# First stage of an attention and feed-forward layer re-ordered, and seven of eight transposes of P handed from TensorE to DMA

### What does this kernel compute?

```python
xn   = _layernorm(x)                                   # x: (4, 2048, 4096)
q    = (xn @ Wq).reshape(B, S, 32, 128)                # 32 heads
k, v = split(xn @ Wkv)                                 # one K and one V for all heads
scores = einsum('bqhd,bkd->bhqk', q, k) * scale + slopes[:, None, None] * rel   # ALiBi
probs  = softmax(where(causal, scores, -inf))
attn   = einsum('bhqk,bkd->bqhd', probs, v).reshape(B, S, H) @ Wo
W      = ((w_q - 128).reshape(O, I // 32, 32) * scales[:, :, None]).reshape(O, I)
out    = x + attn + einsum('bsi,oi->bso', xn, W)
```

### What does the change do?

- First stage: the loads of the K/V weights wait for the first x block, those of the Q weights for the third. K and V of a tile are computed one tile later, in three parts between the transposes of the next tile. Five heads of Q are computed here and not ten; the other 27 are spread over the items, two groups per 9 items and not 11. The square root of the next tile (`std`) comes ahead of a tile's last copy.
- Items: P of the seven query blocks other than `j == 7` is transposed by one DMA each on SyncE's queue, from SBUF straight into `pt`; those of `j == 7` stay on TensorE and ScalarE. P has a buffer for each of the eight items, the small per-item columns too; LAG is 5.
- The evictions of Q and of the product with V go from VectorE to ScalarE. A DMA scratch area of 16384 bytes shrinks to 8192 to make room.

```diff
-LAG = 4
+LAG = 5
+def on_pe(j):
+    return j == 7
...
-Q_BEFORE = {8 + i: [(2 + i, 0)] for i in range(8)}
-Q_AFTER = {3: [(0, 0)], 5: [(1, 0)], 7: [(0, 1), (1, 1)]}
-Q_AFTER.update({8 + i: [(2 + i, 1)] for i in range(8)})
+Q_FILL = {4: [(0, 0)], 6: [(1, 0)], 8: [(0, 1)], 9: [(1, 1)], 10: [(2, 0)], 11: [(2, 1)],
+          12: [(3, 0)], 13: [(3, 1)], 15: [(4, 0)], 16: [(4, 1)]}
+NH1 = 5
...
-QG += [(h, qc) for h in range(10, NH) for qc in range(2)]
+QG += [(h, qc) for h in range(NH1, NH) for qc in range(2)]
-PAIR = 11
+PAIR = 9
...
-    pb = at("pb", [128, 2 * 2048 + 2 * 1024], BF16, offset=O_PB)
+    pb = at("pb", [128, 36 * 256], BF16, offset=O_PB)
...
+        def pt_blocks(j):
+            n = 2 * j + 2
+            if j >= 4:
+                return bass.AP(pt, (j - 4) * 128, [[18 * 512, 128], [512, n], [1, 128]])
+            return bass.AP(pt, 17 * 512 + (3 - j) * 128, [[18 * 512, 128], [-512, n], [1, 128]])
...
 sync_program:
+            for g, (h, j) in enumerate(ITEMS):
+                if on_pe(j):
+                    continue
+                e.wait_ge(pn_ok, g + 1)
+                if h >= 1:
+                    e.wait_ge(av_ok, 2 * h - 1 if j >= 4 else 2 * h)
+                e.dma_start_transpose(out=pt_blocks(j), in_=p_slice(g, 256 * (j + 1))).then_inc(px_ld[g % 8], 16)
...
 gpsimd_program:
+            e.wait_ge(ld[0], 16)
             e.dma_start(out=wkvb[:], in_=wkv_d).then_inc(wkv_ld, 16)
+            e.wait_ge(ld[2], 16)
             for h in range(NH):
...
 vector_program (first stage):
+                if t >= 2:
+                    kt_evict(t - 2)
+                if t >= 1:
+                    kv_evict(t - 1)
...
 scalar_program (items):
+                if LAG <= g < NI + LAG and on_pe(ITEMS[g - LAG][1]):
+                    pt_evict(g - LAG, 0)
+                    pt_evict(g - LAG, 1)
                 if g < NI:
                     exps(g)
+                if g >= 8 and g % 8 == LAG - 1:
+                    av_evict(2 * (g // 8 - 1))
+                if g >= 8 and g % 8 == LAG:
+                    av_evict(2 * (g // 8 - 1) + 1)
...
 tensor_program (first stage):
+            for t in range(NT + 1):
+                if t < NT:
+                    x_transposes(t, 0)
+                    x_transposes(t, 1)
+                if t >= 2:
+                    k_transpose(t - 2)
+                if t >= 1:
+                    kv_product(t - 1, 0, 10)
+                if t < NT:
+                    x_transposes(t, 2)
+                if t >= 1:
+                    kv_product(t - 1, 10, 20)
+                if t < NT:
+                    x_transposes(t, 3)
+                if t >= 1:
+                    kv_product(t - 1, 20, 32)
+                for h, qc in Q_FILL.get(t, []):
...
 tensor_program, by_v (the product with V):
-                e.wait_ge(pe_ok, GR0[8 * h + 7 + lo])
+                for k in range(8):
+                    if ORDER[k] >= 4 and not lo or ORDER[k] < 4 and lo:
+                        if on_pe(ORDER[k]):
+                            e.wait_ge(pe_ok, 2 * (h + 1))
+                        else:
+                            e.wait_ge(px_ld[k], 16 * (h + 1))
...
-                if LAG <= g < NI + LAG:
+                if LAG <= g < NI + LAG and on_pe(ITEMS[g - LAG][1]):
                     p_transposes(g - LAG)
```

More of the change, by code:

```diff
@@ L71, in chunks_of, with group_count @@
     return [(0, n)] if n <= 1024 else [(0, 1024), (1024, n)]
[L74 to L80, removed]
+def on_pe(j):
+    return j == 7
+CH0 = [0]
 for _h, _j in ITEMS:
     CH0.append(CH0[-1] + len(chunks_of(_j)))
-    GR0.append(GR0[-1] + len(groups_of(_j)))
-NCH, NGR = CH0[NI], GR0[NI]
-Q_BEFORE = {8 + i: [(2 + i, 0)] for i in range(8)}
-Q_AFTER = {3: [(0, 0)], 5: [(1, 0)], 7: [(0, 1), (1, 1)]}
-Q_AFTER.update({8 + i: [(2 + i, 1)] for i in range(8)})
+NCH = CH0[NI]
+P_OFF = [256 * sum(_j + 1 for _j in ORDER[:_i]) for _i in range(8)]
+NGR = 2 * NH
+def group_count(g):
+    return 2 * (g // 8 + (1 if g % 8 > ORDER.index(7) else 0))
+Q_FILL = {4: [(0, 0)], 6: [(1, 0)], 8: [(0, 1)], 9: [(1, 1)], 10: [(2, 0)], 11: [(2, 1)],
+          12: [(3, 0)], 13: [(3, 1)], 15: [(4, 0)], 16: [(4, 1)]}
+NH1 = 5
 QG = []
-for _t in range(NT):
-    QG += Q_BEFORE.get(_t, []) + Q_AFTER.get(_t, [])
+for _t in range(NT + 1):
+    QG += Q_FILL.get(_t, [])
 NQ1 = len(QG)
-QG += [(h, qc) for h in range(10, NH) for qc in range(2)]
+QG += [(h, qc) for h in range(NH1, NH) for qc in range(2)]
 QIDX = {g: i for i, g in enumerate(QG)}
-PAIR = 11
+PAIR = 9
 QSTEPS = (len(QG) - NQ1) // 2 * PAIR
@@ L109, in q_upto @@
     p, r = g // PAIR, g % PAIR + 1
-    return min((len(QG) - NQ1) * 32, 64 * p + (r * 32 // 5 if r <= 5 else 32 + (r - 5) * 32 // 6))
+    return min((len(QG) - NQ1) * 32, 64 * p + (r * 8 if r <= 4 else 32 + (r - 4) * 32 // 5))
 FF0 = QSTEPS + 4
@@ L132, in build_rel @@
     return out.astype(np.float32)
-BASE = 16512
+SCRATCH = 8192
+BASE = SCRATCH + 128
 O_XNT = BASE
@@ L143 @@
 O_PB = O_SB + 12288
-O_PT = O_PB + 12288
+O_PT = O_PB + 18432
 O_SM = O_PT + 18432
 def build_nc():
-    nc = bass.Bass("TRN2", target_bir_lowering=False)
+    nc = bass.Bass("TRN2", target_bir_lowering=False, dynamic_dma_scratch_size=SCRATCH)
     x_d = nc.dram_tensor("x", [S, D], F32, kind="ExternalInput").ap()
@@ L191, in build_nc @@
     lnmv = at("lnmv", [128, 2 * 4], F32, offset=O_SM + 2208)
-    mx = at("mx", [128, 4 * 2], F32, offset=O_SM + 2240)
-    sm = at("sm", [128, 4], F32, offset=O_SM + 2272)
-    rc = at("rc", [128, 4], F32, offset=O_SM + 2304)
+    mx = at("mx", [128, 8 * 2], F32, offset=O_SM + 2240)
+    sm = at("sm", [128, 8], F32, offset=O_SM + 2304)
+    rc = at("rc", [128, 8], F32, offset=O_SM + 2336)
     with ExitStack() as stk:
@@ L220, in build_nc @@
         qa_ok = sem("qa_ok")
-        qv_ok = sem("qv_ok")
         sc_ok = sem("sc_ok")
@@ L227, in build_nc @@
         pt_ok = sem("pt_ok")
+        px_ld = [sem(f"px_ld{i}") for i in range(8)]
         pe_ok = sem("pe_ok")
@@ L259, in p_slice @@
         def p_slice(g, n):
-            p0 = g // 2 % 2 * 2048 if g % 2 == 0 else 4096 + g // 2 % 2 * 1024
+            p0 = P_OFF[g % 8]
             return pb[:, p0:p0 + n]
+        def pt_blocks(j):
[3 more added lines that the diff above has]
+            return bass.AP(pt, 17 * 512 + (3 - j) * 128, [[18 * 512, 128], [-512, n], [1, 128]])
         def s_slice(g, a, b):
@@ L290, in sync_program @@
                         e.wait_ge(pt_ok, NGR)
+                        for i in range(8):
+                            if not on_pe(ORDER[i]):
+                                e.wait_ge(px_ld[i], 16 * NH)
                     if ob == 2:
@@ L370, in vector_program @@
             ln_stats(0)
-            for t in range(NT):
+            for t in range(NT + 1):
                 if t + 1 < NT:
                     ln_stats(t + 1)
[L374 to L384, removed]
+                if t >= 2:
+                    kt_evict(t - 2)
+                if t >= 1:
+                    kv_evict(t - 1)
+            kt_evict(NT - 1)
             def row_min(g, k):
@@ L398, in row_min @@
                     e.wait_ge(mx_ok, c)
-                prev = BIG if k == 0 else mx[:, g % 4 * 2:g % 4 * 2 + 1]
+                prev = BIG if k == 0 else mx[:, g % 8 * 2:g % 8 * 2 + 1]
                 e.tensor_tensor_reduce(s_slice(g, a, b), psS[:, c % 2 * 1024:c % 2 * 1024 + b - a],
                                        rel[:, 2048 - n + a:2048 - n + b], -SLOPES[h], prev, ALU.add, ALU.min,
-                                       mx[:, g % 4 * 2 + k:g % 4 * 2 + k + 1]).then_inc(mx_ok, 1)
+                                       mx[:, g % 8 * 2 + k:g % 8 * 2 + k + 1]).then_inc(mx_ok, 1)
             def row_reciprocal(g):
                 e.wait_ge(ex_ok, g + 1)
-                e.reciprocal(rc[:, g % 4:g % 4 + 1], sm[:, g % 4:g % 4 + 1]).then_inc(rc_ok, 1)
+                e.reciprocal(rc[:, g % 8:g % 8 + 1], sm[:, g % 8:g % 8 + 1]).then_inc(rc_ok, 1)
             def normalise(g):
@@ L410, in normalise @@
                 e.wait_ge(rc_ok, g + 1)
-                e.tensor_scalar(p_slice(g, n), p_slice(g, n), rc[:, g % 4:g % 4 + 1], None,
+                e.tensor_scalar(p_slice(g, n), p_slice(g, n), rc[:, g % 8:g % 8 + 1], None,
                                 ALU.mult).then_inc(pn_ok, 1)
[L414 to L418, removed]
             def dequant_part(k):
@@ L428, in vector_program @@
             for g in range(NSTEP):
-                for i in range(NQ1, len(QG)):
-                    if q_upto(g - 2) < (i - NQ1 + 1) * 32 <= q_upto(g - 1):
-                        q_evict(i)
                 if g < NI:
@@ L439, in vector_program @@
                     normalise(g - NORM)
[L440 to L443, removed]
                 if QSTEPS <= g < QSTEPS + 4:
@@ L471, in scalar_program, with std @@
         def scalar_program(e):
+            def std(t):
+                b2 = t % 2
+                e.wait_ge(ln_var, t + 1)
```

(125 more changed lines are left out.)

### What did one profiled run look like?

How to read it: one execution, slowest core, us unless ns; L and a number is a source line. 1 busy time by engine, 2 the same in 40 slices (tenths; PEclk the granted TensorE clock), 3 DMA queues, 4 the chain that set the end, 5 groups by cost and what they waited for, 6 DMA issues and landing times.

```text
span 1939.7 us, 29400 instructions; the slowest of 8 cores (1936.6 to 1939.7 us)
## 1 busy us (share of the span) xinstructions
PE 1823.3 (94%) x10896; PEld 945.0 (49%) x10896; DVE 862.9 (44%) x1727; ACT 740.0 (38%) x1014; POOL 52.0 (3%) x102
## 2 busy tenths in 40 slices
PE   3689998999999999999998999999999999999999
PEld 2545554555555555555554444444444444444444
DVE  3532225777777777777776222212221222122210
ACT  3653445788888878878776000000000000000000
POOL 0000000000000000000000000000000000000000
PEclk9899999999999999999999999999999999999999
DMA  9766642212122221212122956655665566556620
GB/s 239 239 166 139 135 75 42 37 29 39 29 39 31 36 36 32 40 28 42 26 44 50 169 115 133 117 105 111 133 117 107 109 133 121 106 108 131 123 74 22
DMA packets 30523, 174.95 MB, mean 90 GB/s; under 512 B 3504, under 2 KB 7600, under 8 KB 15792
## 3 DMA queue, kind: packets, MB, share of 16 engines
q0 software_dynamic: 14112, 102.80, 33.4%
q1 hardware_dynamic: 16272, 70.26, 10.8%
HBM read 259.06 MB, written 16.78 MB: 142 GB/s over the span
## 4 chain that ended last, share of the span: by engine, by line
PE 86%; issue 4%; ACT 4%; DVE 3%; DMA 3%; DVEq 0%; ACTq 0%; POOLq 0%; SPq 0%
PE psE L692 23%; PE psE L658 23%; PE psQ L550 17%; PE psV L653 6%; PE psT L635 6%; PE psS L621 5%; PE psV L550 3%; PE psKV L588 2%; DMA xblk<-x 2%; ACT pt L526 1%; DVE sb L400 1%; ACT xnt L499 1%; ACT xn_tm L479 1%; DMA wqs<-wq 1%; DVE qat L383 1%
## 5 line engine op out<-in xcount | busy, mean ns | idle before, releaser
L658 PE MATMUL psE<-xnt,wit 128*128 128x512 bf16 x2048 | 449.5, 379 | 0.5 <-DVE wit L426 0.5
L692 PE MATMUL psE<-qat,wot 128*128 128x512 bf16 x2048 | 447.1, 379 | 0.0
L550 PE MATMUL psQ<-xnt,wqs 128*128 128x512 bf16 x1728 | 415.3, 380 | 13.8 <-DVE qat L383 11.9
L515 ACT ACTIVATE pb<-sb,mx 128x2048 bf16<-128x2048 f32 (+7 forms) x256 | 323.4, 1263 | 35.2 <-DVE mx L400 34.2
L526 ACT COPY pt<-psT 128x1024 bf16<-128x1024 bf16 (+5 forms) x384 | 293.4, 801 | 113.0 <-PE psT L635 112.4
L692 PEld LDWEIGHTS psE<-qat,wot 128*128 128x128 bf16 x2048 | 200.7, 98 | 241.3
L658 PEld LDWEIGHTS psE<-xnt,wit 128*128 128x128 bf16 x2048 | 199.4, 98 | 239.1 <-issue 0.7
L400 DVE CUSTOM_DVE_ANT_0 sb<-psS,rel_s 128x1024 f32<-128x1024 f32 (+3 forms) x256 | 261.4, 1021 | 96.2 <-PE psS L621 69.2
L453 DVE SCALAR_TENSOR_TENSOR wit<-wit,sct 128x4096 bf16<-128x4096 bf16 x31 | 137.2, 4425 | 335.3 <-DMA wit<-wqi 335.3
L550 PEld LDWEIGHTS psQ<-xnt,wqs 128*128 128x128 bf16 x1728 | 158.4, 98 | 162.9 <-issue 18.7
L635 PE MATMUL psT<-ident_s,pb 128*128 128x128 bf16 x2304 | 175.9, 219 | 27.2 <-ACT pt L526 26.5
(11 more groups left out here) (44 smaller groups left out, 606.9 us busy)
## 6 DMA issues: line engine op xcount, KB each, us to landing
xblk<-x SPq DMA_DIRECT2D x16, 2048.0 KB, 10.2
wqs<-wq POOLq DMA_DIRECT2D x32, 1024.0 KB, 10.3
wit<-wqi POOLq DMA_DIRECT2D x32, 1024.0 KB, 11.6
wot<-wo POOLq DMA_DIRECT2D x32, 1024.0 KB, 18.8
xo<-xT SPq DMA_DIRECT2D x32, 512.0 KB, 18.5
out<-xo SPq DMA_DIRECT2D x32, 512.0 KB, 14.5
wkvb<-wkv POOLq DMA_DIRECT2D x1, 2048.0 KB, 32.0
sct<-scales SPq DMA_DIRECT2D x32, 64.0 KB, 16.8
```

Source lines behind the costliest of these rows:

```text
L515: e.activation(p_slice(g, n), s_slice(g, 0, n), AF.Exp, bias=mx[:, g % 4 * 2 + k:g % 4 * 2 + k + 1], scale=-1.0, accum_out=sm[:, g % 4:g % ...
L550: ins = e.matmul(q_bank(i)[:], wqs[:, w0:w0 + 128], xnt[:, dt * 1024 + qc * 512:dt * 1024 + (qc + 1) * 512], start=(dt == 0), stop=(dt == 31))
L658: return e.matmul(e_bank(ob, half), wit[ob % 3][:, dt * 128:(dt + 1) * 128], xnt[:, dt * 1024 + half * 512:dt * 1024 + (half + 1) * 512], ...
L692: ins = e.matmul(e_bank(ob, half), wot[ob % 4][:, h * 128:(h + 1) * 128], qat[:, h * 1024 + half * 512:h * 1024 + (half + 1) * 512], start ...
```

### How long did it take before?

| what | value |
|---|---|
| time before, median of 3 runs | 1944.22 us (1943.05 to 2150.09) |
| the profiled execution's own time | 1941.27 us |
| its span on the slowest core | 1939.7 us |
| granted TensorE clock, the 8 cores | 0.992 to 0.996 |
| TensorE matmuls busy | 1823.3 us (94%) |
| VectorE busy | 862.9 us (44%) |
| ScalarE busy | 740.0 us (38%) |
| DMA, mean over the span | 174.95 MB, 90 GB/s |

### Did it help?

Run time went up by 2.2%.

The changed kernel takes 1989.88 us (median of 4 runs) where the kernel before takes 1943.63 us (median of 4): 1.0225 times as long, 95% interval 1.0178 to 1.0271. Two of three stages did not go as forecast. The profiled execution took 1981.49 us; its slowest core spans 1979.9 us, against 1939.7 us.

What follows compares the result with a forecast made beforehand. ScalarE's chain was to pace the first stage's tiles (71 us saved), TensorE to bound the heads (743 to 695, 48 saved), the last stage unchanged: from 1943.63 to 1825 us, range 1785 to 1935.

Steps and rivals of the forecast that it cites:

- First stage: Before the heads: with weights behind x blocks and ten groups of Q gone, ScalarE's chain paces tiles; 306 to about 235 us.
- Ten groups of Q moved into the heads, 69 us: First stage to heads: 5 x 64 matmuls of Q move, 77 us at most, 69 at full pace, added to the heads.
- Transposes of P, 137 us: Heads: 56 of 72 transposes per head leave TensorE, 1792/2304 of 175.9 us, so 137 us less.
- Waits of the heads: Heads: 20 us added for transpose latency and the last head; evictions going to ScalarE are fewer than copies leaving it.
- The crossbar's capacity: Heads: 1.84 MB per head at 157 GB/s takes 12 us, beside 7 of weights, within 21.7; it fits without much to spare.
- strongest way to a slower kernel: Heads: transposes at half the rate of plain loads, 23.5 us a head; heads 966, kernel about 2096 us; slower: 0.17.
- 1309 ns for a block of 128x128: Heads: the skill's time for one block by the crossbar; an estimated 73 us a head one after the other, shown by no run.
- The end of the heads: Where heads meet the last stage: the last stage, from the last scores at 1048.9 us on, does not change.
- the 695 us that the prediction gave the heads: Heads, bounded by TensorE: 743 us less 137 plus 69 is 675, plus 20 gives 695, 48 saved.

### Why was the prediction wrong?

**The main cause.** The forecast was 1825 us, a gain of 6%; measured were 1989.88 against 1943.63 us, a loss of 2.25%. The transposes of P were taken from TensorE as work, and they were also its filler. Without them TensorE meets two waits in the heads, the second stage, that it had hardly met: for ScalarE to empty the single PSUM bank of Q (88.4 us, where it had waited 11.9 for VectorE to do so), and for transposes by DMA that are late because weights are loaded at the same time (14.6 us, and 14.2 right behind the heads). TensorE's idle time in the heads rose from 46 to 129 us and its clock there fell from 1.00 to 0.95, so the heads became 102.5 us longer, more than the 75.9 us that the first stage saved. A second bank for Q brought the heads from 845 to 789 us; with that and no weight loads after head 5 they took 722 us (kernel 1860.53 us), with that and no transposes by DMA after head 0 they took 728 us (kernel 1846.44 us). Both waits together are thus 117 to 123 us, lowered clock included.

**Why one repair was not enough.** The two waits stand in series, and the one for transposes grows when the one for the eviction shrinks. Evicting Q on VectorE again cut its wait from 88 to 43 us and raised that for transposes from 29 to 53: 1941.93 us. Evicting it on ScalarE one item earlier cut 88 to 20 and raised 29 to 59: 1962.07 us. The reverse does not hold: leaving out the transposes by DMA after head 0 left the 88 us as they were, and gave the heads only 11 us (845 to 835): 1954.09 us. The second bank alone gave them 56 us, both together 117. Of the variants that leave no work out, the first stage alone was the fastest (1914.76 and 1915.46 us); the second bank with all transposes by DMA took 1930.83 us.

**First stage: right in size, not in what sets it.** The step was that x blocks would share the DMA engines less with the weights, that ten groups of Q would leave, and that a tile would then run at ScalarE's pace: 306 to about 235 us (its own terms add up to 231.5). It took 230. But 67.7 of the 75.9 us saved are TensorE's work that left (241.6 to 173.9 us busy); its idle time fell by 8.2 us only, and in the first 100 us, where x blocks and weights had shared the engines, it did not fall (47.5 us before, 48.7 after). Nor was it ScalarE's pace where groups of Q run: from 150 to 200 us TensorE was busy for all of the 50 us, ScalarE for 33.6. That the size came out is in part luck. No run parted the new order of loads from the rest of this stage.

**Ten groups of Q moved into the heads, 69 us: right as work, not as time.** With the first stage rebuilt alone, TensorE's busy time in the heads rose by 67.3 us and their span by 49.7, since 17.6 us of idle time were filled. That kernel took 0.986 of the time before.

**Transposes of P, 137 us: mis-sized.** The term was a share of the row's busy sum, 76 ns for each transpose. With the waits out of the way, the heads without those transposes had 679.05 us of busy time, and 763.80 us with them: 84.8 us for the 1752 of them that fall into this stage, 48 ns each. The rest of the row's sum overlaps the matmuls beside it. The Trainium skill (Trainium Kernel Development and Optimization, section "Performance Expectations") calls matmul busy time a bad measure of how close a kernel is to its limit, because matmuls are pipelined. This pair of runs agrees, 48 ns against the row's 76.

**Waits of the heads: the step that failed.** The prediction took the idle time as it was, 46 us, added 20 for the latency of the transposes and the last head, and said of the evictions only that ScalarE loses more work than it gets. That is true (its busy time in the heads went from 596 to 452 us), and the 20 us were near (the waits for transposes were 28.8). The wait for the eviction of Q was put at nothing more than before, and it was 88.4 us and not 11.9. What mattered was ScalarE's order: a group of Q ends, and its eviction stands behind an exponential that waits for VectorE. In one case read in the trace TensorE idled 3.49 us for it, and the matmuls behind ran at 0.50 of full clock. Before, the eviction stood on VectorE and TensorE had transposes of P to do between two groups of Q. What that filler is worth can be read from two runs in which VectorE evicts Q: with all transposes of P on TensorE and the first stage rebuilt the wait was 12.1 us, with seven of eight by DMA 43.2 us (these two differ in their buffers and in the eviction of the product with V as well). The rest, up to 88.4, came with ScalarE. No run had the eviction on ScalarE and all transposes still on TensorE.

**The crossbar's capacity: right, and not the point.** The crossbar is what transposes in the DMAs. Expected were 157 GB/s at full use, from the weight loads, and as the strongest way to a slower kernel half that rate, which would have made it 2096 us. The 57.33 MB that SyncE's queue moved in the heads took 40.4% of 845.4 us on 16 engines: 168 GB/s. The average use of the DMA engines in the heads was 0.62, so the transposes fit, as forecast; the kernel became slower in another way than the one named. What was missed is the wait of one transfer: the issue of a transpose took 1.4 us in the median and 8.0 us while a weight load was under way. The Trainium skill (DMA: Bandwidth & Descriptors, section "Issuing engines are not separate DMA queues") says that DMAs of different issuing engines run on the same 16 DMA engines and interleave. That TensorE's waits for transposes in the heads fell from 54.5 to 2.9 us without the weight loads of another engine (two banks for Q in both) fits this; no row here shows the interleaving itself.

The prediction cited 1309 ns for a block of 128x128 from the Trainium skill (VectorE: DVE Perf Modes, section "The three transpose paths"), an estimated 73 us a head if one block followed the other. That is not the rate of many: 57.33 MB are about 1750 blocks of 32 KB, so 341.5 us of full use are 195 ns each. No run here timed a single block by itself.

**The end of the heads: 13.6 us not foreseen in size.** The last stage was to stay as it was. The last head's transposes share the DMA engines with its first loads. TensorE waited 14.2 us for them in one place; without transposes by DMA the last stage took 887.8 us and not 904.4.

**The sum.** From the 695 us that the prediction gave the heads to the 845 measured: 52 us of work that did not go away (137 less 85), 62.5 us of idle time (128.9 less 46.4 and the 20 allowed), and 37.5 us of busy time at the lower clock (716.5 against 679.0 us for the same matmuls without the waits), less the 2 us by which Q was oversized: 845.

### What carries over to other kernels?

Before work is taken from the engine that sets the pace, look at what it does between the last write to a buffer and the next: that work may be what hides the buffer's eviction, and a second bank may have to come with the change. Where DMA takes over a step inside a pipeline, price the slowest single transfer beside the loads that share the engines, not only the bytes. When undoing one wait brings another forward, take both away before calling either the cause. And when a stage's time comes out as forecast, check that it is the forecast's term that moved.

### What did the runs show of the hardware that was not expected?

- The issue of a transpose by DMA on SyncE's queue took between 1.17 and 11.8 us, 1.44 in the median of 224. In the 188 issues with hardly any weights moving (under 5% of the engines' time) it was 1.40 us in the median and at most 2.69; in the 36 others 4.29 in the median. Those transposes moved in packets of 248 bytes on average (57.33 MB in 230,826 packets).
- After one idle stretch of 3.49 us TensorE's granted clock was 0.50 between 630.0 and 633.4 us, and over the heads 0.95. In the kernel without weight loads after head 5, whose longest wait inside the heads was 2.1 us for a transpose, it was 1.00.
- Over 1700 transposes of 128x128 bf16 by DMA in the heads cost them nothing that can be seen (722 against 728 us without them), as long as nothing else loads. Behind the heads, where the last stage's loads start, they did: 16.1 us of wait in one place, and a last stage of 905.6 against 887.8 us.
